# Two pieces of VectorE work in a deformable convolution given to TensorE and ScalarE

### What is the reference?

```python
def deform_conv(x, w, b, ow, ob):
    off = conv2d(x, ow, ob).reshape(Bn, K, 2, Hh, Ww)          # K = 9 taps, (y, x) offsets
    cy = iy[None, None, :, None] + dy[None, :, None, None] + off[:, :, 0]
    cx = ix[None, None, None, :] + dx[None, :, None, None] + off[:, :, 1]
    y0, x0 = jnp.floor(cy), jnp.floor(cx)
    wy, wx = cy - y0, cx - x0
    ...
    samp = gather(y0i, x0i, (1 - wy) * (1 - wx)) + gather(y0i, x0i + 1, (1 - wy) * wx) \
         + gather(y0i + 1, x0i, wy * (1 - wx)) + gather(y0i + 1, x0i + 1, wy * wx)
    out = jnp.einsum('bckhw,ock->bohw', samp, w.reshape(w.shape[0], Cin, K))
    return out + b[None, :, None, None]

h = jax.nn.relu(group_norm1(deform_conv(x, w1, b1, ow1, ob1), g1, be1)) + x
h = jax.nn.relu(group_norm1(deform_conv(h, w2, b2, ow2, ob2), g2, be2)) + h
```

### What was edited?

It does two things. First, VectorE no longer adds the shared rows. TensorE takes the two rows of the pair before, in SBUF, through an identity matrix of 128 x 128 and accumulates them in PSUM in the contraction of the new pair, ahead of its last tap; this makes four matmuls of 44 and 20 columns a pair for seven pairs of each convolution. ScalarE then copies ten rows of a pair and not eight. Secondly, in batches 2 to 15 the x tents of the third unit (20 of the 64 columns) are made by ScalarE, in one activation Relu(1 - distance) of 128 x 720 elements (780 in the last batch), and VectorE's L812 covers the 44 columns of the first two units. ScalarE's tents are positive where VectorE's are negated, and the scale of the sample copy takes this up.

```diff
--- before.py
+++ after.py
@@ -293,7 +293,7 @@
         s_ar = [sem(f"offsets_arranged_{i}_of_four") for i in range(4)]
         s_u, s_nd, s_g = sem("offset_distances_ready"), sem("y_terms_ready"), sem("tent_products_ready")
         s_un, s_se = sem("samples_ready"), sem("samples_copied")
-        s_ct, s_yc, s_yd = sem("rows_contracted"), sem("rows_copied"), sem("shared_rows_added")
+        s_ct, s_yc = sem("rows_contracted"), sem("rows_copied")
         s_am, s_fd, s_fb = sem("reach_ready"), sem("reach_stored"), sem("reach_loaded")
         s_red = sem("chunk_reach_ready")
         s_rw, s_ro, s_rs, s_rp = (sem("far_weights_ready"), sem("far_offsets_spread"), sem("far_samples_ready"),
@@ -809,7 +809,8 @@
                 rows = in_rows(n)
                 tx, ty = in_at(n, 0), in_at(n, 1)
                 dve.wait_ge(s_u, NB * L + n + 1)
-                link(v.tensor_scalar(cols(tx, rows * W), cols(tx, rows * W), 1.0, 1.0, ALU.min, ALU.subtract))
+                own = cols(tx, rows * W) if n < 2 else ap(tx, [[W, rows], [1, 2 * TW]])
+                link(v.tensor_scalar(own, own, 1.0, 1.0, ALU.min, ALU.subtract))
                 for u in range(NU):
                     unit = NU * n + u
                     part = lambda at: ap(at + u * TW, [[W, rows], [1, 2 * WB[u]]])
@@ -831,14 +832,6 @@
                     for i in range(2):
                         ins = spread_part(v, c, a, b, i)
                 ins.then_inc(s_zv, 1)
-
-            def add_shared_rows(L, j):
-
-                dve.wait_ge(s_yc, NM * L + j + 1)
-                for s in range(2):
-                    for own, new in row_parts(4 + 2 * (j % 2) + s, s, 0, GR * j - 1, 2):
-                        ins = v.tensor_tensor(own, own, new, ALU.add)
-                ins.then_inc(s_yd, 1)
 
             def far_link(ins, last=False):
 
@@ -1001,18 +994,12 @@
                     if n == 0:
                         bound_offsets(L, 3)
                         reach(L, 3)
-                    j = n // 2 - 2
-                    if n % 2 == 0 and j >= 1:
-                        add_shared_rows(L, j)
                 many = far_taps(L)
-                dve.wait_ge(s_yd, (NM - 1) * L + NM - 3)
-                for ch in range(NM - 3):
+                dve.wait_ge(s_yc, NM * L + NM - 1)
+                for ch in range(NM - 2):
                     chunk_stats(YA, ch)
-                for j in (NM - 2, NM - 1):
-                    add_shared_rows(L, j)
-                    dve.wait_ge(s_yd, (NM - 1) * L + j)
-                    chunk_stats(YA, j - 1)
                 dve.wait_ge(s_yc, NM * (L + 1))
+                chunk_stats(YA, NM - 2)
                 link(chunk_stats(YA, NM - 1))
                 far_samples(L, many)
                 channel_stats(vec(f"db{L}"))
@@ -1218,6 +1205,12 @@
                 tx = cols(in_at(n, 0), in_rows(n) * W)
                 a.activation(tx, tx, ACT.Abs, bias=con("minus_q")).then_inc(s_u, 1)
 
+            def last_tents(L, n):
+
+                act.wait_ge(s_u, NB * L + n + 1)
+                part = ap(in_at(n, 0) + 2 * TW, [[W, in_rows(n)], [1, 2 * WB[2]]])
+                a.activation(part, part, ACT.Relu, bias=con("steps", SPAN + 1, 1), scale=-1.0)
+
             def y_terms(L, unit):
 
                 n, u = divmod(unit, NU)
@@ -1236,19 +1229,20 @@
                 if n // 2 >= 2:
                     act.wait_ge(s_ct, NM * L + n // 2 - 1)
                 edge = n in (0, NB - 1)
+                tent = 1.0 if n < 2 or u < 2 else -1.0
                 to = SAMP + n // 2 % 2 * SPAR + n % 2 * SLOTS * K * SX + u * WB[0]
                 for half, sign in ((0, 1.0), (1, -1.0)):
                     ins = a.activation(ap(to + half * 2 * K * SX, [[SR, 2], [SX, 2 * K], [1, w]]),
-                                       ap_ps(bank, [[CH, 2], [w, 2 * K], [1, w]], half * 2 * K * w), ACT.Copy, scale=sign)
+                                       ap_ps(bank, [[CH, 2], [w, 2 * K], [1, w]], half * 2 * K * w), ACT.Copy, scale=sign * tent)
                 if edge:
                     ins = a.activation(ap(SE + u * WB[0], [[3 * SX, 2], [SX, 3], [1, w]]),
                                        ap_ps(bank, [[CH, 2], [w, 3], [1, w]], KR * w), ACT.Copy,
-                                       scale=-1.0 if n == 0 else 1.0)
+                                       scale=-1.0 if n == 0 else tent)
                 ins.then_inc(s_se, 1)
 
             def copy_rows(L, j):
 
-                rho = 1 if j == 0 else 2
+                rho = 1 if j == 0 else 0
                 y = GR * j - 1 + rho
                 act.wait_ge(s_ct, NM * L + j + 1)
                 for s in range(2):
@@ -1282,6 +1276,8 @@
                     n, u = divmod(unit, NU)
                     if unit + RING < UNITS:
                         y_terms(L, unit + RING)
+                    if u == 0 and 2 <= n + 1 < NB:
+                        last_tents(L, n + 1)
                     if u == NU - 1 and n + 2 < NB:
                         distances(L, n + 2)
                         spread_windows(L, n + 2)
@@ -1537,9 +1533,12 @@
                         pe.wait_ge(s_se, UNITS * L + 2 * NU * (j + 1))
                         if j >= 2:
                             pe.wait_ge(s_yc, NM * L + j - 1)
-                        if j >= 3:
-                            pe.wait_ge(s_yd, (NM - 1) * L + j - 2)
                     for k in range(first, end):
+                        if k == K - 1 and j >= 1:
+                            pe.wait_ge(s_yc, NM * L + j)
+                            for s in range(2):
+                                for old, new in row_parts(4 + 2 * (j % 2) + s, s, 0, GR * j - 1, 2):
+                                    t_.matmul(new, con("ident"), old, start=False, stop=False, skip_group_check=True)
                         for r in range(2):
                             for s in range(2):
                                 bank = 4 + 2 * (j % 2) + s
```

### What did one profiled run look like?

The page is one execution under the profiler, slowest core; times in us unless marked ns, Lnnn a source line. Parts: engine busy times, 40 slices in busy tenths (PEclk is TensorE's granted clock), DMA queues, the critical chain, the costliest instruction groups (busy, mean ns, idle before and its releaser), DMA issues.

```text
span 717.1 us, 29386 instructions
## 1 busy us (share of the span) xinstructions
PE 568.6 (79%) x13258; PEld 406.4 (57%) x13258; DVE 600.1 (84%) x853; ACT 452.2 (63%) x803; POOL 217.7 (30%) x386
## 2 busy tenths in 40 slices
PE   2709999999987798888886698769888888659491
PEld 1305887765653576666665465347666666537380
DVE  6998999953439999999998443999999999885866
ACT  2776775233226799999993322669999999251614
POOL 1005000010265475666500027346566550000000
PEclk9959999999999799999999798989999999969796
DMA  5004000000579898888730066979888972000003
GB/s 218 0 1 119 4 4 21 4 4 20 129 227 400 261 309 297 291 280 271 258 132 2 3 172 223 390 238 304 295 287 274 275 259 102 3 1 5 2 5 117
DMA packets 40441, 111.20 MB, mean 155 GB/s; under 512 B 17285, under 2 KB 22085, under 8 KB 32121
## 3 DMA queue, kind: packets, MB, share of 16 engines
q0 software_dynamic: 25152, 87.87, 36.1%
q1 hardware_dynamic: 15160, 21.42, 9.8%
HBM read 92.25 MB, written 19.65 MB: 156 GB/s over the span
## 4 chain that ended last, share of the span: by engine, by line
DVE 51%; PE 40%; issue 4%; ACT 3%; DMA 1%; SPq 0%; DVEq 0%; ACTq 0%
PE psum L1435 12%; DVE arena L820 12%; DVE arena L823 10%; DVE arena L822 10%; PE psum L1489 9%; PE psum L1644 6%; DVE arena L812 5%; PE psum L1523 3%; PE psum L1501 2%; PE psum L1453 2%; PE psum L1654 2%; PE psum L1393 1%; DVE arena L678 1%; PE psum L1547 1%; PE psum L1377 1%
## 5 line engine op out<-in xcount | busy, mean ns | idle before, releaser
L1523 PE MATMUL psum<-arena 64*64 64x297 f32 (+4 forms) x4512 | 219.7, 339 | 46.5 <-DVE arena L823 43.8
L1523 PEld LDWEIGHTS psum<-arena 64*64 64x64 f32 x4512 | 166.4, 136 | 107.0 <-DVE arena L823 53.4
L1740 POOL DMA_DIRECT2D arena<-offsets_by_batch x256 | 150.2, 617 | 127.2 <-DVE arena L823 74.3
L1241 ACT ACTIVATE arena<-psum 128x396 f32<-128x396 f32 (+1 forms) x192 | 86.4, 513 | 36.3 <-PE psum L1523 24.0
L1489 PE MATMUL psum<-arena 32*32 32x512 f32 x2304 | 86.6, 640 | 21.3 <-issue 15.4
L820 DVE SCALAR_TENSOR_TENSOR arena<-arena 128x396 f32<-128x396 f32 (+1 forms) x192 | 98.2, 553 | 1.4 <-ACT arena L1228 0.3
L1435 PE MATMUL psum<-arena 32*32 32x512 f32 x2592 | 93.7, 597 | 0.0
L822 DVE SCALAR_TENSOR_TENSOR arena<-arena 128x792 f32<-128x792 f32 (+3 forms) x96 | 92.2, 961 | 0.0
L823 DVE SCALAR_TENSOR_TENSOR arena<-arena 128x792 f32<-128x792 f32 (+3 forms) x96 | 92.2, 960 | 0.0
L1228 ACT ACTIVATE arena<-arena 128x792 f32<-128x792 f32 (+1 forms) x96 | 82.4, 863 | 1.8 <-DMA arena<-offsets_by_batch 1.8
L1489 PEld LDWEIGHTS psum<-arena 32*32 32x32 f32 x2304 | 49.0, 106 | 56.5 <-issue 42.5
(11 more groups left out here) (169 smaller groups left out, 641.1 us busy)
## 6 DMA issues: line engine op xcount, KB each, us to landing
arena<-offsets_by_batch POOLq DMA_DIRECT2D x224, 288.0 KB, 5.3
arena<-offsets_by_batch POOLq DMA_DIRECT2D x32, 312.0 KB, 6.0
offsets<-arena SPq DMA_DIRECT2D x32, 256.0 KB, 8.0
offsets_by_batch<-offsets SPq DMA_DIRECT2D x184, 24.0 KB
arena<-columns POOLq DMA_DIRECT2D x24, 160.0 KB, 6.4
columns<-arena POOLq DMA_DIRECT2D x8, 320.0 KB, 6.7
arena<-in_x SPq DMA_DIRECT2D x4, 512.0 KB, 5.5
out<-arena SPq DMA_DIRECT2D x8, 256.0 KB, 2.2
```

Source lines behind the costliest of these rows:

```text
L1241: ins = a.activation(ap(to + half * 2 * K * SX, [[SR, 2], [SX, 2 * K], [1, w]]), ap_ps(bank, [[CH, 2], [w, 2 * K], [1, w]], half * 2 * K * ...
L1523: ins = t_.matmul(ps_t(s, bank + r, first * K * w, many * K * w), window, ap(g_at(unit, d0) + first * TW + s * w, [[GS + TW, many], [SLOTS ...
L1740: g.dma_start(cols(in_at(n, axis), in_rows(n) * W, 64 * r + 32 * half, 32), bass.AP(batch_d.tensor, 2 * (4 * r * NB + n) * INS + axis * in ...
```

### How fast was the old version?

| what | value |
| --- | --- |
| median of three runs | 721.15 us (720.96 to 722.04) |
| time of the profiled execution | 719.2 us |
| its span in the profile | 717.1 us |
| VectorE busy in the span | 600.1 us (84%) |
| TensorE matmuls busy | 568.6 us (79%) |
| ScalarE busy | 452.2 us (63%) |
| the stretch 320 to 340 us, steady batches of the first convolution: VectorE, ScalarE, TensorE busy | 19.93, 18.95, 17.36 us of 20 |
| the same stretch: granted TensorE clock | 1.00 |
| share of VectorE and TensorE in the chain that ended last | 51%, 40% |

### What was expected?

VectorE bounds the steady batches before, ScalarE after. Per convolution: steady pairs +1.5 us, last batch -0.6, products about +1.0, statistics 0.5 earlier, so +1.4; both convolutions +2.8, giving 724.0 us, range 719.5 to 728.0.

### Faster or slower?

Slower: a run takes 1.4% more time than it did.

The kernel with the change takes 730.69 us (median of 4 runs, 728.26 to 733.88) beside 721.06 us: 1.0143 times the time before by all runs (the two medians alone give 1.0134), 95% interval 1.0111 to 1.0176. It is slower by about 1.4%; 724.0 us were forecast, with 728.0 as the upper end. The profiled execution took 728.26 us, with a span of 726.2 us beside 717.1 us, so that the traces explain 9.1 us; the two runs near 733 us have no trace.

A forecast was written before the change was run, and what follows sets the result against it.

The forecast's parts named there:

- VectorE bounds the batches before: Steady batches: VectorE, busy 19.93 of 20 us, takes 19.23 us for two batches; the change would lower that to 18.0.
- ScalarE becomes the bound: Steady batches: ScalarE, given two Relus and more row copying, needs 19.4 to 19.5 us a pair, 0.2 to 0.3 slower.
- 0.70 us for each Relu: ScalarE's third-unit tents: each Relu of 128x720 holds it 0.70 us from start to start, like the same-shape activation.
- it still fits: TensorE, 17.36 of 20 us busy, has room for four identity products a pair, at 0.35 us each at most.
- The steady batches: One convolution: six steady pairs at +0.25 us each give +1.5 us.
- the one in the last contraction: End of a convolution: the four products in the last contraction stand on the path and add about 1.0 us.
- VectorE's start of the last batch: Last batch: VectorE sets its time and no longer starts with a full tent pass, saving 0.6 us.
- The earlier statistics: End of a convolution: without the additions the statistics start 0.5 us earlier.
- The way to a faster kernel: VectorE runs up to three units ahead, ScalarE's waits shrink: about 718 us; chance of faster by over 0.2%: 0.24.

### Why was the prediction wrong?

The forecast was 724.0 us with a range to 728.0; the change measured 1.0143 times the time before, 730.7 us. The direction was right, the size was not.

**The main cause is the place of the identity products.** They stand ahead of the last tap, between the second and the third unit of the odd batch. There they lengthen by 1.0 us a closed chain that takes two batches to come round: ScalarE copies the samples of an odd batch's third unit and works on to the first y term of the next odd batch, VectorE multiplies this with the x tents, TensorE contracts the three units of that batch, with the products between the last two, and ScalarE can copy its third unit. The chain takes 19.9 us with the products and about 18.9 without. With the products as the only part of the change the kernel was already 1.0103 times as long, and its pair of batches took 19.87 us, where the full change's took 19.89. With these products ahead of tap 5 instead, again as the only part of the change, the pair took 19.00 us and the kernel 1.0004 times the time before; with the products ahead of the last tap and ScalarE's row copy moved out of the chain, 19.12 us and 1.0010. The products cost at the end of the convolution too, where one set stands in the last batch and one in the last contraction: alone they made the sixteen batches of the first convolution 2.7 us longer and its end 2.6, of which the move to tap 5 took back 1.8. With the products left out of the full change the end was 2.5 us shorter. The full change with the products ahead of tap 5 was not run.

**ScalarE's tents are the second cause.** With the tents of the third unit on ScalarE as the only part of the change the kernel was 1.0048 times as long: ScalarE was full, 20.00 of 20 us, with a pair of 19.55 us. In the batches the two parts hide behind each other, since the slower of the two sets the pace: the sixteen batches of the first convolution took 153.2 us with both, 153.6 with the products alone, 153.3 with the tents alone, and 150.9 before.

Point by point:

- *VectorE bounds the batches before, and needs 18.0 us a pair after.* Right: its busy time fell from 19.93 to 18.16 of 20 us, which is 18.1 us a pair. In the steady batches the relief was worth nothing, as forecast, because other limits lay just below.
- *ScalarE becomes the bound at 19.4 to 19.5 us a pair.* Close for what it described: 19.55 us with the tents alone, and 19.67 where it copied ten rows as well (the full change without its products). It was not the bound, though; the chain was. One term was small: 0.70 us for each Relu was taken from the y term of the same shape, and it held ScalarE for 0.79. This agrees with the Trainium skill ("ScalarE: Activation LUTs", section "What ACT_TABLE_LOAD costs"), which gives about 93 ns more for an activation with a bias from memory: the tents have such a bias, the y terms have none.
- *TensorE gets the products and "it still fits".* This step failed, and it carried the error. Their size was not underrated: 0.35 us each at most was forecast, and a set of four took 1.0 us. But it compared them with TensorE's idle time (17.36 busy of 20 us), a total over the stretch, and so put their cost in a steady pair at nothing. TensorE's idle time lay ahead of the first unit of each batch, as its timeline of the kernel before shows (first and third unit of an odd batch, first unit of the next):

```profile
318.86 2.35 PE L1523 MATMUL psum<-arena 64*64 64x99 f32 x48 [0.85 <-DVE arena L823]
...
324.49 2.01 PE L1523 MATMUL psum<-arena 64*64 64x90 f32 x48
328.27 2.36 PE L1523 MATMUL psum<-arena 64*64 64x99 f32 x48 [1.78 <-DVE arena L823]
```

The products were put behind the second unit, in a stretch without a gap, at whose end ScalarE was waiting. So 1.0 us of TensorE's work went into the chain in full and made it longer than what VectorE or ScalarE needed, with TensorE 18.1 of 20 us busy.

- *The steady batches cost 1.5 us a convolution, the end saves 0.1.* Measured for the first convolution: the batches +2.3 us, the end +2.6. A steady pair cost 0.65 us more and not 0.25; but the first pairs were faster than before (18.47 and 18.40 us for 18.85 and 18.83), and only the later batches were paced by the chain. The end was the larger miss. Of the end, one set of products was in the sum, the one in the last contraction, at 1.0; it cost 1.1 (that contraction took 5.75 us on TensorE for 4.62). The other, of the pair before, stands ahead of the last batch's third unit, where nothing is left to hide it; that was overlooked and cost 1.2 (from TensorE's second unit to its last contraction it was 6.86 us for 5.66). VectorE's start of the last batch, forecast as a gain of 0.6 us, lost 0.7: the tent pass shrank by 0.4 us (1.46 to 1.07), but behind it VectorE waited 1.17 us for ScalarE's y term. The earlier statistics gave back the 0.5 us that were forecast.
- *The way to a faster kernel, in which VectorE runs ahead and ScalarE's waits shrink,* didn't come about. With the tents alone ScalarE's waits were gone (20.00 of 20 us busy) and the pair still took 19.55 us. And VectorE had no lead: in the full change it waited 1.40 us for a y term in each odd batch.

The Trainium skill ("Perfetto Trace Analysis", section "Identifying the Most-Contended Engine") says to find the engine with the highest occupancy and to optimize this one first. Here that was VectorE, and both parts of the change did so; easing it by 1.8 of 20 us made the kernel slower, because the work went onto a neighbour with 1.3 us of slack in 19.2 and into a chain with about 0.4. Here the measurement speaks against that rule taken alone.

The second convolution has no finer account. Its batches and end together took 179.5 us and not 171.7; 2.3 us of that are a gap on VectorE ahead of the statistics' aggregation, told below, and the other 5.5 are taken, without a finer reading, for the same costs as in the first (4.8).

### What carries over to other kernels?

Where several engines hand small pieces round in a ring of buffers, add up the chain that comes back to its own start, over as many steps as the ring lets it, and compare that sum with the busiest engine's time; work put into the chain costs its full length as soon as the chain is the longer one, though no engine looks full. Before you move work to an engine with idle time, look where in the order the idle time lies and who waits at the end of the stretch in which the work is put: here one line of code, tap 5 for tap 8, was worth 1% of the kernel (with the products as the only change). And an engine that shows 19.91 of 20 us may still be held by another; it was the run that took its work away and didn't get faster that told.

### What did the runs show beside that?

The place of "issue" gaps, in which an engine waits for nothing that the profile shows, moved with the program. In the second convolution the aggregation L588 stood behind such a gap in five kernels whose VectorE program lacked the additions (2.87 to 3.15 us), and not in the kernel before and the one with the tents alone, which have them (0.58 and 0.59). VectorE's timeline of the kernel before, and then that of the kernel after:

```profile
626.44 0.37 DVE L588 BATCH_NORM_AGGREGATE arena<-arena 128x2 f32<-128x48 f32 x1 [0.58 <-DVE arena L584]
```

```profile
635.41 0.37 DVE L588 BATCH_NORM_AGGREGATE arena<-arena 128x2 f32<-128x48 f32 x1 [2.87 <-issue]
```

The other way round, the stretch between the end of the first convolution and the first batch of the second took 61.0 to 61.3 us in the three kernels without identity products and 57.0 to 57.7 in four with them. TensorE's timeline of the kernel before has a gap of 3.94 us in this stretch, that of the kernel after one of 1.52, which is 2.4 of the 3.5 us between these two:

```profile
433.09 15.39 PE L1489 MATMUL psum<-arena 32*32 32x512 f32 x383 [3.94 <-issue]
```

```profile
433.32 18.72 PE L1485 MATMUL psum<-arena 32*32 32x512 f32 x511 [1.52 <-issue]
```

So the 9.1 us between the two spans are +4.8 in the first convolution, -3.5 between the two, +7.8 in the second with 2.3 of them in the VectorE gap, and nothing in the rest. This is also why leaving the products out of the full change shortened the two convolutions by 2.5 and 2.9 us and the span by only 1.6: between them 3.3 us came back, and 0.5 elsewhere. No run tested what causes these gaps. The Trainium skill ("Runtime: NRT & Kernel Launch", section "Instruction fetch mechanics") says that instructions are fetched in blocks of 256 and that the cost of crossing into a new block is mostly hidden. Gaps that move when the number of instructions changes would fit such blocks, with a cost that is not hidden; no run here shows it.
